# A four-layer graph network on one core: every engine's order and every PSUM bank assigned anew

**Profile.** How to read it: one execution, slowest core, us unless ns; L and a number is a source line. 1 busy time by engine, 2 the same in 40 slices (tenths; PEclk the granted TensorE clock), 3 DMA queues, 4 the chain that set the end, 5 groups by cost and what they waited for, 6 DMA issues and landing times. The chain is left out here.

```text
span 1169.1 us, 26405 instructions
## 1 busy us (share of the span) xinstructions
PE 1057.2 (90%) x9333; PEld 778.1 (67%) x9333; DVE 924.0 (79%) x2514; ACT 740.8 (63%) x1901; POOL 260.1 (22%) x381
## 2 busy tenths in 40 slices
PE   2898999999999999999999999999999999889763
...
DVE  4458898898898988888897888888898897877432
...
PEclk9999999999999999999999999999999999899876
...
DMA packets 9490, 12.97 MB, mean 11 GB/s; under 512 B 2705, under 2 KB 5009, under 8 KB 9233
## 3 DMA queue, kind: packets, MB, share of 16 engines
...
## 5 line engine op out<-in xcount | busy, mean ns | idle before, releaser
L1119 DVE SCALAR_TENSOR_TENSOR P<-bank,t2e,mask_t 128x512 f32<-128x512 f32 x512 | 347.4, 740 | 22.7 <-PE bank L561 22.7
L941 DVE CUSTOM_DVE_ANT_0 probs<-bank,mask_add 128x512 f32<-128x512 f32 x256 | 171.3, 679 | 26.0 <-PE bank L462 25.5
L703 ACT ACTIVATE probs<-probs,neg_max 128x512 f32<-128x512 f32 x256 | 183.0, 717 | 13.2 <-DVE neg_max L949 13.1
L713 ACT ACTIVATE probs_t<-bank 128x512 f32<-128x512 f32 x256 | 148.3, 598 | 56.6 <-PE bank L470 55.8
L470 PE MATMUL bank<-ident,probs 128*128 128x128 f32 x1024 | 143.9, 276 | 10.7 <-ACT probs L703 6.6
L470 PEld LDWEIGHTS bank<-ident,probs 128*128 128x128 f32 x1024 | 113.8, 141 | 34.0 <-issue 16.1
L612 PE MATMUL bank<-t,l_P 128*128 128x257 f32 x512 | 125.2, 392 | 9.4 <-DVE l_P L1051 9.3
L571 PE MATMUL bank<-P,GH 128*32 128x512 f32 x1024 | 120.6, 613 | 10.4 <-issue 5.2
L612 PEld LDWEIGHTS bank<-t,l_P 128*128 128x128 f32 x512 | 95.0, 194 | 36.5 <-DVE l_P L1051 17.2
L748 ACT ACTIVATE x<-x,shift_l,rstd_l 128x128 f32<-128x128 f32 x256 | 104.1, 486 | 16.3 <-POOL shift_l L1252 16.1
L571 PEld LDWEIGHTS bank<-P,GH 128*32 128x32 f32 x1024 | 31.3, 112 | 84.0 <-issue 76.5
...
## 6 DMA issues: line engine op xcount, KB each, us to landing
...
```

What stands on the lines that cost most here:

```text
L703: act.activation(e, e, ACT.Exp, bias=neg_max[:, m:m + 1], scale=SCALE0, accum_out=g.of(den0)[:, m:m + 1])\
L713: act.activation(probs_t[c % 2][:, h, :, :].rearrange("p j n -> p (j n)"), ps("l0_t", g, m)[:, :], ACT.Copy)\
L941: dve.tensor_tensor_reduce(probs[c % 2][:, h, :], ps("l0_s", g, m)[:, :], mask_add[:, c, :], 1.0, -3.0e38, ALU.add, ALU.max, row_max[:, m: ...
L1119: last = dve.scalar_tensor_tensor(P2[:, h % GROUP2, j, :], ps("l2_s", g, h)[:, :], g.of(t2e)[:, j, h:h + 1], mask_t[:, j, :], ALU.max, ALU ...
```

**Timings so far.**

| | us | share of the span |
|---|---|---|
| profiled execution | 1170.96 | |
| its span | 1169.1 | |
| TensorE matmul busy | 1057.2 | 90% |
| TensorE weight load busy | 778.1 | 67% |
| VectorE busy | 924.0 | 79% |
| ScalarE busy | 740.8 | 63% |
| GpSimd busy | 260.1 | 22% |

**Reference program.**

```python
x0 = x                                       # 16 graphs x 512 nodes x 128, float32; adj 512 x 512
x1 = layernorm(x0 + L0(x0, adj))             # 4 heads of 32, softmax(q k^T / sqrt(32)) masked by adj
x2 = layernorm(x1 + L1(x1, adj))             # one head: softmax(leaky_relu(s_i + d_j)) masked, times h
x3 = layernorm(x2 + L2(x2, adj))             # 8 heads of 16, the same form with a prior term, then W_out
out = layernorm(x3 + L3(x3, adj))            # MLP 128->256, unmasked attention (256), elu, MLP 256->128,
                                             # masked attention (128), elu, relu, with residuals
```

**Modification.** All five strings of the orders except the one of the store and load queue are replaced, and so is the string of banks. The stages, their number, the buffers and the waits inside the stages are the same; only which instruction of an engine comes after which, and which of the eight banks a use gets, differ. The new strings are laid out from pitches measured for the instructions. The core of the diff, with the lines in which TensorE handles layer 0 of graph 6, the end of its list, and pieces of the others:

```diff
 ORDER = {
     "pe":
...
-        "f6f6B2q4k5k5f6u3r4a7g6e6C2s4J1s4f6J1f6C2s4f6f6v3e6l5C2s4C2f6m5f6I1f6w3f6g6g6t4f6s4s4f6D2D2n5f6n5f6b7"
-        "g6E2s4s4c7h6x3F2F2u4d7i6y3y3e7z3z3z3z3G2t4A3o5e7H2j6p5p5B3k6k6f7f7q5f7u4r5f7a8e7g7C3s5J2s5f7J2f7C3s5"
...
-        "CaJ9scfefevbeeCaldscCafefefemdgefetcI9wbfegefefefescscndndgeheDaDascscbfEacfucxbieFaFadfybybefzbzbzb"
-        "zbtcAbGajeefodHaucpdpdkekeBbvcffqdffffrdffefgfCbsdJasdffCbJaffsdCbCblesdffffffffffmefftdIawcefDbDbgf"
-        "gfsdsdneneEbffffsdsdffffFbFbgfudhfxcGbycyctdHbzczczczcoeJbAcifJbBcpepeudqeCcreIbCcjfsesesekfkfCcvdCc"
-        "wdselfteDcDcsesemfEcxdseseFcFcydydueGczdzdzdzdteAdHcnfBdnfueJcJcCdCdCdCdIcveofwepfpfqfrfDdDdsfsfsfsf"
-        "EdxeFdFdyeyeGdzezezezeHdtfAeJdBeJdsfsfsfsfCeCeCeCeufIdtfufvfDeDewfEeFeFeGexfHeyfyfzfzfzfzfJeAfJeBfCf"
+        "C2j5s4J1e6u3s4C2C2s4s4k5k5f6f6f6f6C2l5I1f6v3f6d6f6a7w3m5f6e6g6g6t4D2D2e6n5c7s4s4x3s4s4n5f6f6f6f6f6f6"
+        "b7E2y3g6F2F2y3f6o5f6z3z3G2z3z3H2p5A3g6h6p5u4i6q5B3e7t4J2r5C3j6s5J2e7u4s5s5s5C3C3k6k6f7f7f7f7C3l6I2f7"
...
+        "gehepducieqdBbeftcJardCbjesdJaefucsdCbCbsdsdkekeffffffffCbleIaffvcffdfffwcffmetdefneDbDbgfgfefnesdsd"
+        "xcsdsdffffffffEbycgfFbFbycffffGbzczczczcHboeffffAcpepegfhfqeudBcifretdJbCcjfseJbudseCcCcsesekfkfIbCc"
+        "lfvdwdmfteDcDcnfsesesesenfEcxdueFcFcydydGczdzdHczdzdteAdofJcpfBdpfJcqfueCdrfCdIcsfCdsfCdsfsfvewetfDd"
+        "DdsfsfsfsfEdxeufFdFdyeyeGdzezezezeHdtfAeJdBeJdufCeCeIdCeCevfwfDeDexfEeyfyfFeFezfzfzfzfGeAfHeBfJeCfCf"
+        "CfCfJeDfDfIeEfFfFfGfHfJfJfIf",
     "act":
...
-        "x2g5m4F1x2r3n4d6d6o4d6o4y2d6h5e6e6i5e6i5e6a7d6p4d6f6d6d6e6H1A2e6H1A2e6t3I1e6J1d6d6j5d6e6d6A2e6A2e6e6"
...
+        "x2F1x2x2o4f5y2o4g5r3H1d6p4d6h5A2d6d6H1I1J1i5i5e6e6e6d6A2d6A2e6d6t3d6A2e6j5e6a7e6e6B2C2f6f6K1r4d6d6d6"
...
     "dve":
...
-        "G3v5c7w5G3b7O2b7y4j6m4H3x5P2b7x5P2H3b7x5c7b7k6b7l6b7x5b7H3c7H3Q2n6n6n6n6R2S2d7T2e7U2x5I3o6z4o6A4J3B4"
-        "J3x5f7x5g7K3h7p6i7q6L3x5M3b8y5b8m5b8C4b8a8c8D4O3E4O3b8O3b8r6b8G4s6G4t6G4u6b8v6c8w6G4y5O3b8j7b8x6P3m5"
...
+        "w5H3x5P2b7y4b7x5b7m4b7x5j6c7H3Q2H3x5H3R2k6S2l6T2a7U2n6n6n6b7n6b7I3b7b7z4c7A4J3B4J3b7b7b7o6b7c7o6x5p6"
+        "d7q6e7x5x5x5K3L3M3C4O3D4O3E4O3f7O3r6y5m5g7G4h7G4i7G4b8G4b8s6b8t6b8P3c8u6v6w6H4x6P3b8y5b8x6b8m5b8x6j7"
...
 BANK_OF_USE = (
-    "01234567012345675061725340617245361027456301274506327145026713405627143120361236570462153702461367105324671250"
-    "46371520643712656352640327507312654073125745267506235106752313430246765641635274735014061375402416375045124651"
...
+    "01234567012345670512673045126743015267413502647130526471320654713260514732513470123056471205364712053674156327"
+    "01650342175064327153064153706572064572160473421650744230427132746016501327450173421074531027164052731640143650"
...
```

More of the change, by code:

```diff
@@ L49 @@
     "pe":
[L50 to L54, removed]
@@ L55 @@
-        "E0y1y1F0F0i4o3z1z1z1z1G0e5A1t2H0e5B1j4p3p3f5f5f5k4q3k4f5u2a6r3g5e5C1s3J0s3f5f5C1J0s3f5f5v2e5C1l4s3C1"
-        "f5f5f5m4g5f5t3I0f5w2g5f5f5f5s3s3n4n4g5h5D1D1b6s3s3c6E1u3d6x2i5F1F1y2y2G1z2z2z2z2e6t3o4A2H1e6j5p4p4f6"
-        "f6f6B2q4k5k5f6u3r4a7g6e6C2s4J1s4f6J1f6C2s4f6f6v3e6l5C2s4C2f6m5f6I1f6w3f6g6g6t4f6s4s4f6D2D2n5f6n5f6b7"
-        "g6E2s4s4c7h6x3F2F2u4d7i6y3y3e7z3z3z3z3G2t4A3o5e7H2j6p5p5B3k6k6f7f7q5f7u4r5f7a8e7g7C3s5J2s5f7J2f7C3s5"
-        "f7f7v4e7C3l6s5C3f7f7f7m6g7f7t5I2w4f7g7f7f7f7s5s5n6n6g7h7D3D3b8s5s5c8E3u5d8x4i7F3F3y4y4G3z4z4z4z4e8t5"
@@ L60 @@
[L60 to L69, removed]
@@ L75 @@
-        "CfCfCfIeDfDfEfFfFfGfHfJfJfIf",
-    "act":
[L77 to L83, removed]
-        "x2g5m4F1x2r3n4d6d6o4d6o4y2d6h5e6e6i5e6i5e6a7d6p4d6f6d6d6e6H1A2e6H1A2e6t3I1e6J1d6d6j5d6e6d6A2e6A2e6e6"
[L85 to L101, removed]
@@ L102 @@
-    "dve":
[L103 to L111, removed]
-        "G3v5c7w5G3b7O2b7y4j6m4H3x5P2b7x5P2H3b7x5c7b7k6b7l6b7x5b7H3c7H3Q2n6n6n6n6R2S2d7T2e7U2x5I3o6z4o6A4J3B4"
-        "J3x5f7x5g7K3h7p6i7q6L3x5M3b8y5b8m5b8C4b8a8c8D4O3E4O3b8O3b8r6b8G4s6G4t6G4u6b8v6c8w6G4y5O3b8j7b8x6P3m5"
-        "H4b8x6P3H4b8x6c8b8k7b8l7b8x6b8H4c8H4Q3n7n7n7n7R3S3d8T3e8U3x6I4o7z5o7A5J4B5J4x6f8x6g8K4h8p7i8q7L4x6M4"
-        "b9y6b9m6b9C5b9a9c9D5O4E5O4b9O4b9r7b9G5s7G5t7G5u7b9v7c9w7G5O4b9y6b9j8x7P4m6H5b9x7P4H5b9x7c9b9k8b9l8b9"
-        "x7b9H5c9H5Q4n8n8n8n8R4S4d9T4e9U4x7I5o8z6o8A6J5B6J5x7f9x7g9K5h9p8i9q8L5x7M5bay7bam7baC6baaacaD6O5E6O5"
-        "baO5bar8baG6s8G6t8G6u8bav8caw8G6y7O5baj9bax8P5m7H6bax8P5H6bax8cabak9bal9bax8baH6caH6Q5n9n9n9n9R5S5da"
-        "T5eaU5x8I6o9z7o9A7J6B7J6x8fax8gaK6hap9iaq9L6x8M6bby8bbm8bbC7bbabcbD7O6E7O6bbO6bbr9bbG7s9G7t9G7u9bbv9"
-        "cbw9G7y8jabbO6bbx9m8P6H7bbx9P6H7bbx9cbbbkabblabbx9bbH7cbH7Q6nanananaR6S6dbT6ebU6x9I7oaz8oaA8J7B8J7x9"
-        "fbx9gbK7hbpaibqaL7x9M7bcy9bcm9bcC8bcacccD8O7E8O7bcO7bcrabcG8saG8taG8uabcvaccwaG8y9O7bcjbbcxaP7m9H8bc"
-        "xaP7H8bcxaccbckbbclbbcxabcH8ccH8Q7nbnbnbnbR7S7dcT7ecU7xaI8obz9obA9J8B9J8xafcxagcK8hcpbicqbL8xaM8bdya"
-        "bdmabdC9bdadcdD9O8E9O8bdO8bdrbbdG9sbG9tbG9ubbdvbcdwbG9O8bdyabdjcxbP8maH9bdxbP8H9bdxbcdbdkcbdlcbdxbbd"
-        "H9cdH9Q8ncncncncR8S8ddT8edU8xbI9oczaocAaJ9BaJ9xbfdxbgdK9hdpcidqcL9xbM9beybbembbeCabeaeceDaO9EaO9beO9"
-        "bercbeGascGatcGaucbevccewcGaybjdbeO9bexcmbP9HabexcP9HabexccebekdbeldbexcbeHaceHaQ9ndndndndR9S9deT9ee"
-        "U9xcIaodzbodAbJaBbJaxcfexcgexchepdieqdKabfCbbfycbfmcbfLaDbMaEbcfbfafbfycbfmcbfOardOasdOatdGbudGbvdGb"
-        "wdcfGbbfOabfjebfxdbfPacfHbxdPaHbxdHbHbkelexdQaneneneneIbRaSabfTabfUabfJbbfJboecfxdzcoeAcdfBcxdefxdKb"
-        "xdpeLbqeMbffydmdObObObObCcPbDcEcgfhfPbifGcGcreGcseGcteydQbmdHcueveRbweSbHcTbxeUbjfHcxeHcxezdxeIcAdkf"
-        "BdlfJcJcxenfxeKcxeLcxeCdMcyenfmenfnfDdEdOcOcofOcGdOcGdyeGdmeGdPcofPcHdpfqfHdHdQcHdRcScTcUcrfsftfufvf"
-        "IdwfzeJdAexfBeJdxfxfKdxfLdMdCeOdOdOdOdDeEePdGeGeGePdGexfHexfHexfQdxfRdHeyfHemfSdTdUdyfmfIeJeJezfAfBf"
-        "KeLeMeOeOeOeOeCfPeDfEfPeGfGfGfGfQeHfHfHfHfReSeTeUeIfJfJfKfLfMfOfOfOfOfPfPfQfRfSfTfUf",
@@ L131 @@
-    "pool":
-        "a0a1b0c0d0a2e0f0g0h0i0b1c1d1j0a3e1f1g1h1i1b2c2d2a4j1p0q0r0e2f2g2h2i2b3c3a5d3j2e3s0p1q1r1f3g3h3i3b4c4"
-        "d4t0a6j3u0e4s1v0w0x0p2q2r2f4b5c5g4d5h4i4t1a7j4u1e5s2v1w1x1p3q3r3f5g5h5i5b6c6d6t2a8j5u2e6s3v2w2x2p4q4"
-        "r4f6b7c7g6d7h6i6t3a9j6u3e7s4v3w3x3p5q5r5f7b8c8g7d8h7i7t4aaj7u4e8s5v4w4x4p6q6r6f8b9c9g8d9h8i8t5abj8u5"
-        "e9s6v5w5x5p7q7r7f9bacag9dah9i9t6acj9u6eas7v6w6x6p8q8r8fabbcbgadbhaiat7adjau7ebs8v7w7x7p9q9r9fbbcccgb"
-        "dchbibt8aejbu8ecs9v8w8x8paqarafcbdcdgcddhcict9afjcu9edsav9w9x9pbqbrbfdbecegddehdidtajduasbeevawaxapc"
-        "qcrcfegehetbiebfubcfdfjevbwbxbscpdqdrdeftcffucgfhfifsdvcwcxcjfpeqeretdudsevdwdxdpfqfrfteuesfvewexetf"
+        "a0c0b0d0a1e0e0c1b1d1f0f0f0f0e0f0g0f0f0f0e0f0g0f0f0f0e1f0f0g0f0f0e1f1g0h0f1f1i0f1f1e1g1f1f1a2f1e1j0f1"
@@ new lines @@
+        "f1k0k0f1g1l0f1c2m0b2g1f1e2n0n0f1f1f1e2f2f2d2f2f2g1h1e2o0f2f2i1p0f2p0g2f2q0e2r0a3g2f2j1f2f2s0s0s0f2s0"
+        "k1k1f2g2c3b3l1f2f2d3f2e3g2t0m1h2s0s0s0s0i2u0f3f3f3n1n1a4f3j2g3e3k2k2c4t0l2e3o1f3m2f3p1p1f3b4f3d4q1e3"
+        "r1g3u0f3f3f3f3s1s1s1s1f3v0f3g3w0n2n2f3f3e4g3t1h3x0s1i3s1s1y0y0s1u1f4z0z0z0z0o2a5f4f4j3p2f4p2k3k3e4A0"
+        "l3q2g4c5B0e4t1r2C0m3f4u1s2s2s2s2C0C0C0v1f4f4w1n3n3f4e4g4t2D0D0x1s2s2s2s2f4f4f4f4f4f4b5g4f4f4E0y1y1F0"
+        "F0o3z1z1G0z1z1H0p3A1g4h4p3u2i4q3B1e5t2J0r3C1j4s3J0e5u2s3s3s3C1C1k4k4f5f5f5f5C1l4I0f5v2f5d5f5a6w2m4f5"
@@ new lines @@
+        "e5g5g5t3D1D1e5n4c6n4x2s3s3s3s3f5f5f5f5f5f5b6f5g5f5E1y2y2F1F1o4z2z2G1z2z2H1p4A2g5h5p4u3i5q4B2e6t3J1r4"
+        "C2j5s4J1e6u3s4C2C2s4s4k5k5f6f6f6f6C2l5I1f6v3f6d6f6a7w3m5f6e6g6g6t4D2D2e6n5c7s4s4x3s4s4n5f6f6f6f6f6f6"
+        "b7E2y3g6F2F2y3f6o5f6z3z3G2z3z3H2p5A3g6h6p5u4i6q5B3e7t4J2r5C3j6s5J2e7u4s5s5s5C3C3k6k6f7f7f7f7C3l6I2f7"
+        "v4f7d7f7a8w4m6f7e7g7g7t5D3D3e7n6c8n6x4s5s5s5s5f7f7f7f7f7f7b8f7g7f7E3y4y4F3F3o6z4z4G3z4z4H3p6A4g7h7p6"
+        "u5i7q6B4e8t5J3r6C4j7s6J3e8u5s6s6s6C4C4k7k7f8f8f8f8C4l7I3f8v5f8d8f8a9w5m7f8e8g8g8t6D4D4e8n7c9n7x5s6s6"
@@ new lines @@
+        "s6s6b9f8f8f8f8f8f8f8f8g8E4y5y5F4F4o7z5z5G4z5z5H4p7A5g8h8p7u6i8q7B5e9t6J4r7C5j8s7J4e9s7u6s7s7C5C5k8k8"
+        "f9f9f9f9l8C5I4f9v6f9d9f9aaw6m8f9e9g9g9t7D5D5e9n8cas7s7x6s7s7n8f9f9f9f9f9f9baE5y6g9F5F5y6f9o8f9z6z6G5"
+        "z6z6H5p8A6g9h9p8u7i9q8B6eat7J5r8C6j9s8J5eau7s8C6C6s8s8k9k9fafafafaC6l9I5fav7fadafaabw7m9faeagagat8D6"
+        "D6ean9cbn9x7s8s8s8s8bbfafafafafafaE6y7gaF6F6y7o9fafaz7z7G6z7z7H6p9A7gahap9u8iaq9B7ebt8J6r9C7jas9J6eb"
+        "u8s9s9s9C7C7kakafbfbfbfbC7laI6fbv8fbdbfbacw8mafbebgbgbt9D7D7ebnaccnax8s9s9s9s9fbfbfbfbfbfbbcfbgbfbE7"
@@ new lines @@
+        "y8y8F7F7oaz8z8G7z8z8H7paA8gbhbpau9ibqaB8ect9J7raC8jbsaJ7ecu9saC8C8sasakbkbfcfcfcfcC8lbI7fcv9fcdcfcad"
+        "w9mbfcecgcgctaD8D8ecnbnbx9cdsasasasafcfcfcfcfcfcbdfcgcfcE8y9y9F8F8obz9z9G8z9z9H8pbA9gchcpbuaicqbB9ed"
+        "taJ8rbC9jcsbJ8eduasbsbsbC9C9kckcfdfdfdfdC9lcI8fdvafdddfdaewamcfdedgdgdtbD9D9ednccesbsbxasbsbncfdfdfd"
+        "fdfdfdbeE9yagdF9F9yafdocfdzazaG9zazaH9pcAagdhdpcubidqcBaeetbJ9rcCajdscJ9eeubscCaCascsckdkdfefefefeCa"
+        "ldI9fevbfedefeafwbmdfeeegegetcDaDaeendcfscscscscxbndbffefefefefefeEaybgeFaFaybfeodfezbzbGazbzbHapdAb"
@@ new lines @@
```

(28 more changed lines are left out.)

58 lines of the change are left out of this document (46 added, 12 removed).

**Outcome.** The kernel now needs 2.6% less time.

The kernel after the change takes 1140.91 us (median of four runs, 1140.41 to 1140.98), against 1170.32 us for the one before (also four runs): a ratio of 0.9742, 95% interval 0.9725 to 0.9759, so 29.4 us less.

The account below looks back on a forecast made before the run. The prediction took TensorE to bound the kernel. From 1170.5 us it took 7 us for the middle and 5 for the tail, giving 1158.5, say 1159 us, with a range of 1145 to 1177 us.

Parts of the forecast that it names:

- Nothing is removed, so TensorE's busy time stays within a few us and only its idle time can move.: Whole kernel: same instructions and waits, so TensorE's busy 1057 us holds within a few us; only idle time moves.
- The middle gives back 7 us, a third of its 22 us of idle time.: Roughly 800 us of middle, 2.8% idle on TensorE, 22 us: the new order recovers a third, 7 us.
- The tail gives 5 us.: Three stretches from 1040 to 1130 us lack 21.8 of 90 us; the new TensorE list fills some, 5 us.
- the two waits that the prediction named: Tail: transposes of v waiting for VectorE, 9.9 us, and the last transposes of out_t, 5.6 us.
- the 90 us that it looked at: Tail, 1040 to 1130 us: TensorE lacks 21.8 of 90 us, of which 5 us was taken as recoverable.
- The fill: Start of the kernel, where the first graphs enter: the prediction has no term for it.
- The rival: Four l2_s uses hold four banks, costing TensorE 1 us per graph: about 1186 us; chance of slower by over 0.3%: 0.20.

**Why the prediction was right about the direction and wrong about the size.**

The prediction was 1159 us, with 1145 to 1177 as its range; the kernel takes 1140.91. The main cause of the 29.4 us is the order of the lists: TensorE finds work at hand where it used to wait, in all three phases (the first graphs, the middle, the last graphs). With the new order in the first 310 us alone the kernel took 1160.1 us beside 1170.7 (10.5 us); with the middle new too, 1151.6 us (8.5 more); the new order of the last graphs brings it to 1140.9 (10.7 more), or 7 us when it is put behind the old middle. About 3 of the first 10.5 us are by the PSUM banks, which had to be dealt again: the old order with banks dealt again, up to 855 us, was 2.9 us ahead. Summed from the start times over the whole program, TensorE's waits between entries of its list are about 22 us shorter, an estimate that takes for each kind of joint its shortest time in the traces as the one without a wait.

- *Nothing is removed, so TensorE's busy time stays within a few us and only its idle time can move.* This step failed. Busy time fell by 11.9 us (1057.2 to 1045.3), idle time by 18.0. A wait counts as busy in this profile as long as the matmul ahead of it is still shown: behind one transpose 0.87 us were lost and 0.71 shown. By the estimate of 22 us above that is about 4 of the 11.9. TensorE also changes its form less often, 269 times and not 313 by its list, at about 93 ns each: 4 us more. The rest was not taken apart. The Trainium skill, page "Perfetto Trace Analysis", section "Identifying the Most-Contended Engine", says that the share of matmul busy time is no good measure of the distance to the roofline, since matmuls are pipelined. This trace agrees: the middle before was 97% busy (583.3 of 600 us), which leaves 1.8 us of idle time per graph, and yet 2.9 of its 66.1 us were waits.
- *The middle gives back 7 us, a third of its 22 us of idle time.* About right in size: 8.5 us measured, and TensorE's idle time from 300 to 900 us fell from 16.7 to 10.9 us. But the third was taken without a row or a place in the list behind it, so that it fits is luck. What held the period at 66.1 us, against 64.7 after, is a few fixed places in TensorE's list: with three entries of that list moved, the rest of the orders old and the banks dealt again, the period was 64.9 us.
- *The tail gives 5 us.* This term was too small: 10.7 us behind the new middle, 7 behind the old. That the last graph's work would be placed among that of the graph before is what happened: its last transposes of layer 0 come 195 us before the end and not 214, yet its products of attention in layer 1 end 154 us before the end and not 143. But the two waits that the prediction named stayed (for v, 9.9 us before and 10.7 after; for out_t, 5.6 and 4.7), and the 90 us that it looked at still lack 19.4 us. More was filled ahead of them: from 200 to 160 us before the end TensorE is busy for 36.4 of 40 us and not 33.0. The granted clock differs as well, 0.72 in the last 40 us and 0.63 before; what that gives was not taken apart.
- *The fill.* This is the step that failed most: the prediction put it at nothing, without a reason, and the kernel with the new order in the first 310 us alone gained 10.5 us, about 7 of them by the order of the fill. The stretch from 35 to 200 us had 14.4 us of TensorE idle time before, and has 8.2 now. Which entries of the list give this was not taken apart.
- *The rival: four uses of banks in a row by l2_s (transposes of one head of layer 2), which VectorE empties slowly in l2_p, hold four banks and stop TensorE.* It did not come about. Of TensorE's waits from 300 to 900 us after the change none ends with l2_p; before there were eight, 1.8 us in all. Banks are a side matter: dealt again under the old order, they took 0.3 us from the period. The new orders were not run with another deal of banks, so the share of the new string of banks itself is not shown.
- *What no step named.* GpSimd's add for layer 0 fell beside VectorE's small subtraction of layer 2 in eight of nine graphs from 300 to 900 us and stretched it from 0.19 to 1.28 us. Swapping two entries of GpSimd's list, with nothing else changed, gave 65.5 us per graph and 1164.8 us beside 1170.7: TensorE no longer waited for VectorE ahead of the product of attention in layer 3. Together with the three moves of TensorE's list it gave 64.0 us and 1152.2 us beside 1171.6: four entries per graph and banks dealt again, without a new fill or drain, bring 19 us. What this collision is worth inside the new orders was not taken apart; there the subtraction has a median of 191 ns.

Not shown by a run of its own: why the new order of the last graphs gains 10.7 us behind the new middle and 7 us behind the old. The trace of the latter kernel has TensorE idle for 6.1 of the 35 us behind the place where the old order ends and the new one begins, against none in the kernel before, which is enough for the difference.
